# Regrouping TensorE's work inside an attention chunk, with transposes in halves and a bank for projected rows

**Profiler page.** How to read it: one execution, slowest core, us unless ns; L and a number is a source line. 1 busy time by engine, 2 the same in 40 slices (tenths; PEclk the granted TensorE clock), 3 DMA queues, 4 the chain that set the end, 5 groups by cost and what they waited for, 6 DMA issues and landing times. The chain is left out here.

```text
span 2294.2 us, 43575 instructions
## 1 busy us (share of the span) xinstructions
PE 2057.3 (90%) x16381; PEld 1796.4 (78%) x16381; DVE 1402.2 (61%) x3053; ACT 831.7 (36%) x1582; POOL 1211.8 (53%) x1058
## 2 busy tenths in 40 slices
PE   5379999999999994789999999459999999999996
PEld 4269999999998993577777777249989999999996
DVE  6856565665656654566666666855665656656655
ACT  4423332332333322444444454332332323323332
POOL 5176666666766665344444544244545444545444
PEclk9789999999999997899999999789999999999998
DMA  7722332433333333344444444432424333334233
GB/s 257 137 69 46 79 82 45 82 51 78 83 46 83 80 48 71 65 102 110 103 98 90 102 110 101 76 66 41 85 43 82 82 46 83 76 53 79 48 78 43
DMA packets 153525, 183.45 MB, mean 80 GB/s; under 512 B 34800, under 2 KB 131312, under 8 KB 153328
## 3 DMA queue, kind: packets, MB, share of 16 engines
q0 software_dynamic: 54272, 70.08, 19.3%
q1 hardware_dynamic: 98240, 102.39, 18.0%
q10 hardware_dynamic: 976, 10.50, 1.4%
HBM read 114.36 MB, written 61.21 MB: 77 GB/s over the span
## 5 line engine op out<-in xcount | busy, mean ns | idle before, releaser
L667 ACT ACTIVATE f_gelu<-f_ps_up 128x512 f32<-128x512 f32 x514 | 307.3, 598 | 974.0 <-PE f_ps_up L71 974.0
L712 DVE CAST f_gh<-f_gelu 128x512 fp32r<-128x512 f32 x514 | 234.0, 455 | 572.8 <-ACT f_gelu L667 569.6
L69 PE MATMUL f_ps_out<-f_wdh,f_gh 128*128 128x256 f32 x2048 | 574.9, 281 | 4.7 <-DVE f_gl L64 4.5
L70 PE MATMUL f_ps_out<-f_wdh,f_gl 128*128 128x256 f32 x2048 | 572.1, 279 | 0.0
L71 PE MATMUL f_ps_out<-f_wdl,f_gh 128*128 128x256 f32 x2048 | 570.6, 279 | 0.0
L69 PE MATMUL f_ps_up<-f_xh,f_wgh 128*128 128x512 f32 x1028 | 412.8, 402 | 5.7 <-DVE f_xl L64 5.7
L69 PEld LDWEIGHTS f_ps_out<-f_wdh,f_gh 128*128 128x128 f32 x2048 | 385.6, 188 | 34.0 <-DVE f_gl L64 11.9
L71 PE MATMUL f_ps_up<-f_xl,f_wgh 128*128 128x512 f32 x1028 | 408.2, 397 | 0.0
L70 PE MATMUL f_ps_up<-f_xh,f_wgl 128*128 128x512 f32 x1028 | 408.1, 397 | 0.0
L70 PEld LDWEIGHTS f_ps_out<-f_wdh,f_gl 128*128 128x128 f32 x2048 | 384.7, 188 | 22.9
L71 PEld LDWEIGHTS f_ps_out<-f_wdl,f_gh 128*128 128x128 f32 x2048 | 385.3, 188 | 0.0
(11 more groups left out here) (232 smaller groups left out, 3144.4 us busy)
## 6 DMA issues: line engine op xcount, KB each, us to landing
f_wg_raw<-in_w_gate SPq DMA_DIRECT2D x18, 1024.0 KB, 5.0
f_wd_raw<-in_w_down SPq DMA_DIRECT2D x18, 1024.0 KB, 8.5
a_qx<-a_q SPq DMA_DIRECT2D x136, 128.0 KB, 4.3
a_xb<-after_moe SPq DMA_DIRECT2D x20, 512.0 KB, 3.8
a_xr<-after_moe SPq DMA_DIRECT2D x18, 512.0 KB, 5.8
r_x<-in_x SPq DMA_DIRECT2D x16, 512.0 KB, 9.2
out_rows<-a_x SPq DMA_DIRECT2D x16, 512.0 KB, 3.0
dispatch_rows<-a_x SPq DMA_DIRECT2D x16, 512.0 KB, 5.2
```

Source lines behind the costliest of these rows:

```text
L69: nc.tensor.matmul(out, ah, bh, start=first, stop=False)
L70: nc.tensor.matmul(out, al, bh, start=False, stop=False)
L667: nc.scalar.activation(g[s][:], ps_up[s][:], ACT.Gelu).then_inc(g_ready, 1)
L712: nc.vector.tensor_copy(gh[s][:], g[s][:]).then_inc(gh_ready, 1)
```

**Timings so far.**

- time, median of 3: 2297.14 us (2294.62 to 2300.43)
- profiled execution: 2295.93 us, span 2294.2 us
- busy over the span: PE 90%, PEld 78%, DVE 61%, ACT 36%, POOL 53%
- PE busy in 50 us of the attention stage, from 1150 on: 45.48 us, granted clock 1.00
- DVE, ACT, POOL busy in the same 50 us: 33.13, 23.43, 21.95 us

**Computes.**

```python
x = x + 0.5 * ffn(layernorm(x), wg, w_gate, w_down)
x = x + attn(layernorm(x), Wq, bq, Wk, bk, Wv, bv, Wo, bo, gamma)
x = x + 0.5 * ffn(layernorm(x), wg, w_gate, w_down)

def attn(x, ...):
    q, k, v = ...                              # three projections with bias, split in heads
    scores = einsum('bhqd,bhkd->bhqk', q, k)
    scores = scores * causal * decay           # no softmax; decay = gamma ** position of the query
    out = einsum('bhqk,bhkd->bhqd', scores, v)
    return out @ Wo.T + bo
```

**Change tried.** Per slot TensorE's order was: scores, outputs (for each k: state product, then products within the chunk), transposed keys, values, queries or keys, output projection, state update, and then transposes or logits. It becomes: scores, both state products, transposed keys, state update, transposes (half a block at a time, in all four slots), products within the chunk, logits, values, queries or keys, output projection. The queries of the next block are made in slots 1 and 2 instead of 0, the keys in 0 and 1 instead of 1 and 2. The transposed keys, the output projection and the logits go to a bank `ps_r` of their own, which `ps_t` frees by being halved. Queries are rounded and expanded by halves k = 0 and k = 1, in slots 2 and 3 instead of 1, so sixteen DMAs of half the size a block. The other engines' lists follow; the copy of the logits goes from VectorE to ScalarE.

```diff
-        ps_t = ps("ps_t", [P, KD, BLK])
+        ps_t = ps("ps_t", [P, KD, 2, P])
+        ps_r = ps("ps_r", [P, BLK])
@@ sync: queries
-            def expand_queries(b, s):
-                sp.wait_ge(ql_ready, b + 1)
+            def expand_queries(b, s, k):
+                sp.wait_ge(ql_ready, 2 * b + k + 1)
                 for h in range(HH):
-                    sp.dma_start(qx[s][rows, :, :, h % 2, :].bitcast(F32), q2[rows].bitcast(F32)).then_inc(qx_in[s], 16)
+                    sp.dma_start(qx[s][rows, :, k, h % 2, :].bitcast(F32), q2[rows, :, k].bitcast(F32)).then_inc(qx_in[s], 16)
...
-                if t == 1:
-                    expand_queries(b + 1, 1 - s)
+                if t == 2:
+                    expand_queries(b + 1, 1 - s, 0)
                 if t == 3:
                     sp.wait_ge(xn_ready, 2 * b + 6)
                     load_x(b + 4, s)
+                    expand_queries(b + 1, 1 - s, 1)
@@ scalar: slot
                 if t == 0:
-                    turned(b + 1, 1 - s)
+                    root(b + 2)
                 if t == 3:
-                    by_expert(b - 1)
+                    high_queries(b + 1, 1 - s, 1)
                 scores(q, j % 2)
+                keys_by_token(q + 1, (j + 1) % NV)
+                if t < 2 and not first:
+                    rows3(b - 1, t)
+                if t >= 2:
+                    turned(b + 2, s, t - 2)
+                if t == 3:
+                    logits_out(b - 1)
                 if not first:
                     heads(q - 1, (j - 1) % 2)
-                keys_by_token(q + 1, (j + 1) % NV)
...
@@ vector: slot
-                if j >= 2 and not first:
-                    running_state(r, j - 2)
                 scores(q, j % 2)
-                if t == 0:
-                    turned(b + 1, 1 - s)
+                if t >= 2:
+                    low_queries(b + 1, 1 - s, t - 2)
+                if j <= NR - 1 and not first:
+                    running_state(r, j - 1)
+                if t >= 2:
+                    turned(b + 2, s, t - 2)
                 if not first:
                     heads(q - 1, (j - 1) % 2)
                 values(q + 1, (j + 1) % NV)
-                if t == 0:
-                    queries(b + 1, 1 - s)
-                if t == 1:
-                    low_queries(b + 1, 1 - s)
+                if t == 0:
+                    roots_in(ch, b + 2)
+                if t in (1, 2):
+                    queries(b + 1, 1 - s, t - 1)
                 if not first:
                     projected(ch, r, j - 1)
@@ tensor: scores
                 pe.wait_ge(vx_ready, q + 1)
-                pe.wait_ge(kd_ready, q + 1)
-                if not first:
-                    pe.wait_ge(x2_ready, q)
                 if t == 0:
                     pe.wait_ge(kl_ready, 2 * b + 2)
-                    pe.wait_ge(qx_in[s], 16 * HH * turns(r, j // TPB))
+                    pe.wait_ge(qx_in[s], 16 * HH * KD * turns(r, j // TPB))
@@ tensor: outputs, in two functions
+            def outputs_before(r, i):
+                q, b, s, t = place(r, i)
+                pe.wait_ge(st_ready, (NR - 1) * r + i)
+                for k in range(KD):
+                    nc.tensor.matmul(ps_o[:, k, :], state[(i - 1) % 2][:, k, :], qt[s][:, k, t * CH:(t + 1) * CH],
+                                     start=(k == 0), stop=False, skip_group_check=True)
+            def outputs_within(r, i):
+                q = NR * r + i
                 pe.wait_ge(ss_dve, 2 * q + 2)
                 pe.wait_ge(masked, 2 * q + 2)
-                if i > 0:
-                    pe.wait_ge(st_ready, (NR - 1) * r + i)
                 for k in range(KD):
-                    if i > 0:
-                        nc.tensor.matmul(ps_o[:, k, :], state[(i - 1) % 2][:, k, :], qt[s][:, k, t * CH:(t + 1) * CH],
-                                         start=True, stop=False, skip_group_check=True)
                     for odd in range(2):
                         for g in range(NSUB):
...
@@ tensor: slot
                 scores(r, j, first)
-                if not first:
...
-                    outputs(r, j - 1)
-                pe.wait_ge(ss_dve, 2 * q + 2)
+                if j >= 2 and not first:
+                    outputs_before(r, j - 1)
+                if first:
+                    pe.wait_ge(kd_ready, 1)
+                else:
+                    pe.wait_ge(x2_ready, q)
                 if t == 3:
                     pe.wait_ge(kt_ready, 2 * b + 4)
                 keys_by_token(nxt, (j + 1) % TPB, (j + 1) % NV)
+                if j <= NR - 1 and not first:
+                    running_state(j - 1)
+                if t < 2 and not first:
...
+                    turn_rows3(b - 1, 1 - s, t)
+                if t == 2:
+                    pe.wait_ge(xt3_ready, 2 * b + 2)
+                    turn_rows(b + 2, 0)
+                if t == 3:
+                    pe.wait_ge(xtl_ready, 2 * b + 5)
+                    turn_rows(b + 2, 1)
+                    pe.wait_ge(kd_ready, q + 2)
+                    nc.tensor.transpose(ps_r[:, D:D + P], lt[:], c["ident"][:]).then_inc(lg_done, 1)
+                if not first:
+                    outputs_within(r, j - 1)
+                if t == 2:
+                    pe.wait_ge(kd_ready, q + 2)
+                    logits_by_expert(nc, c["wgc"], ps_r[:, D:D + P], xt3).then_inc(lt_done, 1)
+                pe.wait_ge(ss_dve, 2 * q + 1)
                 values(nxt, (j + 1) % TPB)
-                if t == 0:
-                    pe.wait_ge(xtl_ready, b + 2)
-                    for k in range(KD):
-                        pe.wait_ge(ss_act, 2 * q + k + 1)
-                        queries(1 - s, k)
-                if t in (1, 2):
-                    pe.wait_ge(ss_act, 2 * q + t)
-                    keys(1 - s, t - 1)
+                if t == 1:
+                    pe.wait_ge(ss_act, 2 * q + 1)
+                    queries(1 - s, 0)
+                if t in (0, 1):
+                    pe.wait_ge(ss_act, 2 * q + 1 + t)
+                    keys(1 - s, t)
+                if t == 2:
+                    pe.wait_ge(ss_act, 2 * q + 2)
+                    queries(1 - s, 1)
                 if not first:
...
                     result(q - 1, (j - 1) % 2)
-                    if j <= NR - 1:
-                        running_state(j - 1)
```

More of the change, by code:

```diff
@@ L846, in attention @@
         stats3, mv3b, mv3, sd3 = sb("st3", [P, 6]), sb("mv3b", [P, TPB, 2]), sb("mv3", [P, NT, 2]), sb("sd3", [P, NT])
-        ps_t = ps("ps_t", [P, KD, BLK])
+        ps_t = ps("ps_t", [P, KD, 2, P])
         ps_w = [ps(f"ps_w{i}", [P, BLK]) for i in range(NSUB)]
-        ps_o = ps("ps_o", [P, 4, CH])
+        ps_r = ps("ps_r", [P, BLK])
+        ps_o = ps("ps_o", [P, KD, CH])
         ps_st = ps("ps_st", [P, KD, P])
@@ L922, in _ @@
             sp.wait_ge(zeroed, 1)
-            expand_queries(0, 0)
+            for k in range(KD):
+                expand_queries(0, 0, k)
             sp.wait_ge(zeroed, 2)
@@ L932, in _ @@
             sp.wait_ge(xr_in[1], 16 * (B + 1))
-            sp.wait_ge(qx_in[0], 16 * HH * (B + 1))
-            sp.wait_ge(qx_in[1], 16 * HH * B)
+            sp.wait_ge(qx_in[0], 16 * HH * KD * (B + 1))
+            sp.wait_ge(qx_in[1], 16 * HH * KD * B)
         @block.gpsimd
@@ L957, in slot @@
                 masked_scores(q, j % 2)
-                if t == 1:
+                if t == 3:
                     add_bias(1 - s, turns(r, j // TPB + 1))
-                if t >= 2:
-                    low_keys(b + 1, 1 - s, t - 2)
+                if t in (1, 2):
+                    low_keys(b + 1, 1 - s, t - 1)
             nc.gpsimd.memset(qx[0][:].bitcast(F32), 0.0)
@@ L967, in _ @@
             nc.gpsimd.memset(x2[1][:], 1.0).then_inc(x2_ready, 1)
+            nc.gpsimd.memset(xt3[:, :, 0:2 * P], 0.0).then_inc(xt3_ready, 1)
             for s in range(2):
@@ L991, in normalised, with turned, high_queries @@
                 last.then_inc(xn_ready, 1)
[L993 to L999, removed]
+            def turned(b, s, half):
+                act.wait_ge(x_turned, 2 * b + half + 1)
+                nc.scalar.copy(xth[s][:, :, half * 2 * P:(half + 1) * 2 * P],
+                               ps_t[:].rearrange("p k t i -> p k (t i)")).then_inc(xth_ready, 1)
+            def high_queries(b, s, k):
+                act.wait_ge(q_taken, 2 * b + k + 1)
+                nc.scalar.copy(q2[:, 0, k], qt[s][:, k]).then_inc(qh_ready, 1)
             def keys(b, s, k):
@@ L1015, in heads, with rows3, logits_out @@
                 act.wait_ge(o_done, q + 1)
-                nc.scalar.copy(oth[p][:], ps_o[:, 0:KD, :]).then_inc(oth_ready, 1)
+                nc.scalar.copy(oth[p][:], ps_o[:]).then_inc(oth_ready, 1)
             def keys_by_token(q, v):
                 act.wait_ge(kd_done, q + 1)
[L1020 to L1024, removed]
+                nc.scalar.copy(kd[v][:], ps_r[:, 0:D]).then_inc(kd_ready, 1)
+            def rows3(b, half):
```

(207 more changed lines are left out.)

**Forecast.** TensorE, about nine tenths busy, was taken to bound the attention stage. Per block, 3.6 us saved against 3.7 to 6.3 us added in the fourth chunk gave 2 to 43 us more in all: likeliest 2310 us, range 2266 to 2338.

**Outcome.** Change in run time: +2.0%.

The changed kernel takes 2344.91 us (median, 2342.95 to 2346.78) against 2297.88 us before in the same runs: ratio 1.0205, 95% interval 1.0188 to 1.0223, so 47 us slower.

A forecast was written before the change was run, and what follows sets the result against it.

The forecast's parts named there:

- The direction and its cause: Attention stage: slower (chance 0.57), as the queries' late second half costs more than is saved, 2 to 43 us in all.
- The gain: TensorE in the attention stage: fewer waits and changes of matmul kind save 3.6 us a block over 16 blocks.
- The two waits that it quoted: TensorE waiting for VectorE's masked state, 26.2 us, and for masked scores before the key transposes, 11.4 us; both removed.
- The price that it put on changes of kind: TensorE's switches between wide and narrow matmuls: 0.2 to 0.3 us less per chunk, about 1.2 us a block.
- The new wait for the low half of the heads: TensorE in each block: about 0.9 us left for the low half of the heads, counted only in the faster case.
- the other side: Faster case, chance 0.28: smaller transfers land before the next scores, saving 2.7 us in each of 16 blocks, 2254 us.
- The lateness: Fourth chunk of each block: queries' second half lands 5 to 8 us after issuing can start; chunk becomes 9 to 11.6 us.
- The step that failed: Block sum: fourth chunk 3.7 to 6.3 us over its work, against 3.6 saved, gives 0.1 to 2.7 us more per block.
- the likeliest value: Whole kernel: 2310 us as the likeliest time, within a range of 2266 to 2338 us.

**Why the time went up by 47 us, and where the prediction was wrong.**

**What happened.** The change gains and loses, and it loses more. With the queries projected and copied one slot earlier (the keys one slot later), and all the rest of the change kept, the kernel took 2249.5 us against 2298.8 us before the change in the same runs: the regrouping, the early state update and the separate bank are worth 49 us. In the change as it stands the copies of the second half of the queries are issued in the fourth slot and needed by the next slot's scores. TensorE then stands 4.6 us in each of 16 blocks, about 74 us in all, and runs the next 3.6 us at a granted clock of 0.53, which lengthens that slot. Together these cost 95 us (2344.9 less 2249.5). 95 less 49 is 46, the 47 us measured but for rounding and noise.

**The direction and its cause: right.** The prediction said slower, because the queries' second half is copied too late for the next block's scores. It was so: with those copies alone left out the kernel took 2239.2 us (one run), with them made a slot earlier 2249.5 us.

**The gain: right.** The prediction counted waits and changes between kinds of matmul at 3.6 us a block, 58 us in all. Measured: 49 us with the queries a slot earlier, 60 us with the late copies left out; the average block fell from 31.1 to 28.2 and 27.8 us. The two waits that it quoted come to 38 us. A third, of 7.2 us, fell too and wasn't in its sum: the scores waiting for VectorE to have read the projected rows out of the shared bank. The price that it put on changes of kind (about 19 us) is not shown: no run separates it. The new wait for the low half of the heads, 0.9 us a block, which it allowed for on the other side only, stands nowhere in the waits of the changed kernel.

**The lateness: right.** It foretold a fourth slot of 9 to 11.6 us; it takes 10.4, against 6.8 before. The work in it is 5.8 us (with the late copies left out) where 5.3 was foretold. It put the transfers at 5 to 8 us from the ready low half to landing; they take 6.9. It allowed 0.4 to 0.7 us an issue, as if smaller transfers might be issued faster. They are, by little: eight issues of 128 KB held the queue 5.5 us, eight of 64 KB hold it 5.06 us. With four of the eight on a second queue the wait fell from 4.6 to 2.9 us and the time to 2315.6 us.

**The step that failed: what TensorE does after the wait.** The prediction added the longer fourth slot, 3.7 to 6.3 us more than its work, to the saving, and left every other slot at full speed: the lower clock behind a wait is no term of its sum. But the slot behind the wait starts at the lower clock: the four passes of its state product take 1.22 us instead of 0.71, and it takes 8.5 us on average. With TensorE kept busy through the wait by transposes that nothing reads, the copies still as late, that slot took 6.7 us on average and the kernel 2321.4 us, 23.5 us less. 2321 us lies inside the range of 2266 to 2338; the missing term, about 1.5 us in each of 16 blocks, carried the time past its upper end. The Trainium skill describes this in "TensorE: Matmul & The Clock Gate", section "HAM oscillation — how this bites in real kernels": a matmul kernel that waits for a DMA in each step pays for the clock in each step. By that rule the traces agree: granted clock 0.53 for 3.6 us behind the wait in the changed kernel, 1.00 with the wait filled.

**A second, smaller fault: the likeliest value.** 2310 us stood for 13 us lost out of an interval of 2 to 43 us, nearer to its lower end than the rows spoke for. The prediction's own sum with the measured fourth slot, 10.4 us where its work is 5.3, gives 5.1 less 3.6, or 1.5 us a block and about 25 us lost. That is close to what the kernel lost with the wait filled, 23 us (2321.4 less 2298.8), so but for the clock the sum holds. Some of that is luck: by the traces the fourth slot is 4.7 us longer than its work, not 5.1, and the rest of the change saves 3.3 us a block, not 3.6, and these two misses nearly cancel.

**What to carry to other kernels.**

Before work is regrouped for the engine that bounds a stage, follow each value that goes by DMA from its last producer to its first reader, and count the number of issues and not only the bytes: here eight issues took 5.5 us at 128 KB each and 5.1 us at 64 KB, and at 64 KB 2.4 us to landing came on top of the last issue. A wait of the bounding engine costs more than its length where the granted clock falls behind it; look at the clock in the stretch after a long wait, and put that stretch into the sum. Shortening the wait need not bring the clock back: cut from 4.6 to 2.9 us, it still left most of the slots behind it slow. A change with several parts can hold a good one and a bad one: here moving the queries by one slot turns 2% slower into 2% faster.

**What the runs showed of the hardware that was not expected.**

- The time to issue one of these transfers hardly depends on its size: median 0.634 us for 128 KB (136 of them, before) and 0.593 us for 64 KB (272, after). The time from issue to landing does: median 4.3 us for 128 KB and 2.4 us for 64 KB.
- A subtraction of two SBUF operands on VectorE can take twice as long beside GpSimd. The low half of the queries, 128x512, took 1.14 or 1.29 us in the third slots and about 0.7 us in the fourth, both while GpSimd masked scores; the timeline of the kernel after, third slot:

```profile
1199.24 2.99 POOL L955 TENSOR_TENSOR a_ss<-a_ss,causal 128x512 f32<-128x512 f32 x2 [4.07 <-ACT a_ss L1017]
...
1199.79 1.29 DVE L64 TENSOR_TENSOR a_q<-a_qt,a_q 128x512 fp32r<-128x512 f32 x1
```

  Where it has no such neighbour GpSimd's pair takes 2.52 us (at 1191.41 in the same trace). The Trainium skill, "SBUF — State Buffer", section "SBUF: two separate sides", says that such a VectorE instruction and a GpSimd instruction that reads SBUF exclude each other for a whole instruction. The durations fit that: in this third slot VectorE's instruction is 0.6 us longer and GpSimd's pair 0.5, and in the fourth slot behind it, where VectorE's takes 0.69 us, GpSimd's pair alone is longer (2.98 us at 1206.65). No run here was made to test it.
